# Loads of the adjacency half tiles issued from ScalarE's queue instead of SyncE's

### Which function is being tuned?

```python
Wh = h @ W.T
norms = jnp.linalg.norm(Wh, axis=1, keepdims=True)
sim = Wh @ Wh.T / (norms * norms.T + EPS)
mask = (adj > 0) | jnp.eye(N, dtype=bool)
alpha = jax.nn.softmax(jnp.where(mask, sim, -jnp.inf), axis=1)
x = layernorm(x + alpha @ Wh)
# second layer: mask @ x / max(deg, 1), two linear maps, their combination, relu
x = layernorm(x + L1(x, adj, W_self, b_self, W_nb, b_nb, W_comb, b_comb))
```

### What does the change do?

In the attention stage SyncE no longer waits for a sign operation and no longer issues the adjacency load behind it. ScalarE does both, right behind its own Sign of the same half: it waits until that instruction is complete and starts the DMA of the same half of the next tile on its own queue. The loads ahead of the attention stage stay with SyncE. Buffers, sizes and the number of DMAs are the same.

```diff
@@ -345,9 +345,6 @@
                         load_x(2 * (c - 1) + k // 2)
                     load_ahead(s, c, k)
                     keep_exps(s, c, k)
-                    for tile, r in halves_packed(s, c, k):
-                        if tile < NT - 1:
-                            next_adj(tile, r)
                     for tile in tiles_finished(s, c, k):
                         move_words(tile)
 
@@ -798,6 +795,14 @@
                         high_values(k + 1)
                     for tile, r in halves_packed(s, c, k):
                         take_signs(tile, r)
+                        next_adj(tile, r)
+
+            def next_adj(tile, r):
+
+                if tile < NT - 1:
+                    act.wait_ge(signed, half(tile, r))
+                    act.dma_start(adj_in[:, r, :], adj[(tile + 1) * P:(tile + 2) * P,
+                                                       r * HALF:(r + 1) * HALF]).then_inc(adj_ready[r], 16)
```

### Where does the old version spend its time?

How to read it: one execution, slowest core, us unless ns; L and a number is a source line. 1 busy time by engine, 2 the same in 40 slices (tenths; PEclk the granted TensorE clock), 3 DMA queues, 4 the chain that set the end, 5 groups by cost and what they waited for, 6 DMA issues and landing times.

```text
span 884.6 us, 14952 instructions
## 1 busy us (share of the span) xinstructions
PE 849.1 (96%) x5830; PEld 580.3 (66%) x5830; DVE 617.6 (70%) x1680; ACT 350.7 (40%) x429; POOL 30.2 (3%) x44
## 2 busy tenths in 40 slices
PE   6788999999999999999999989999999999999996
PEld 5664666666667667777777858877455455555585
DVE  2778867786697678778788778798465465465474
ACT  3999767655665546556454533121100000000000
POOL 1110000000000000000000000000000000000000
PEclk9998999999999999999999999999999999999998
DMA  7862999876688798999999999992111011011000
GB/s 270 253 217 83 278 342 286 239 213 205 194 220 232 193 248 188 275 226 237 284 253 247 260 244 202 174 166 34 39 34 45 27 25 47 25 25 48 24 26 24
DMA packets 229030, 147.14 MB, mean 166 GB/s; under 512 B 149728, under 2 KB 220768, under 8 KB 220768
## 3 DMA queue, kind: packets, MB, share of 16 engines
q1 hardware_dynamic: 226896, 144.74, 64.3%
q10 hardware_dynamic: 2064, 1.44, 0.5%
HBM read 76.94 MB, written 33.55 MB: 125 GB/s over the span
## 4 chain that ended last, share of the span: by engine, by line
issue 89%; DVE 4%; ACT 2%; PE 2%; DMA 1%; POOL 1%; SPq 0%; POOLq 0%; DVEq 0%
DVE values L966 1%; DVE mask L890 1%; ACT edges L732 1%; ACT similar L722 1%; PE ps L456 1%; DMA exps_split<-in_x_dram 1%; PE ps L445 1%; DVE exps_split L997 1%; DMA Ph<-in_L_gnn_W_dram 1%; DVE mask L885 1%; ACT square_junk L714 0%; PE ps L469 0%; PE ps L502 0%; DVE Pl L1021 0%; DVE Ph L1021 0%
## 5 line engine op out<-in xcount | busy, mean ns | idle before, releaser
L553 PE MATMUL ps<-values,Ph 128*128 128x257 f16 x1024 | 279.9, 273 | 6.4 <-DVE Pl L1021 3.4
L555 PE MATMUL ps<-values,Ph 128*128 128x256 f16 x1024 | 280.9, 274 | 0.0
L557 PE MATMUL ps<-values,Pl 128*128 128x257 f16 x1024 | 279.2, 273 | 0.0
L529 PE MATMUL ps<-similar 128*128 128x512 f16 x864 | 200.8, 381 | 3.1 <-DVE exps_split L997 2.9
L605 PE MATMUL ps<-mask,values 128*128 128x512 f16 x896 | 195.7, 379 | 0.4 <-DVE mask L919 0.4
L919 DVE TENSOR_SCALAR mask<-words 128x512 uint16<-128x512 uint16 (+1 forms) x544 | 127.9, 280 | 46.7 <-PE ps L605 46.2
L605 PEld LDWEIGHTS ps<-mask,values 128*128 128x128 f16 x896 | 87.6, 98 | 103.6 <-DVE mask L919 0.9
L770 ACT ACTIVATE ps<-ps,exp_bias 128x1024 f32<-128x1024 f32 (+1 forms) x80 | 80.1, 1001 | 170.4 <-PE ps L529 170.3
L529 PEld LDWEIGHTS ps<-similar 128*128 128x128 f16 x864 | 84.3, 98 | 90.7 <-DVE exps_split L997 4.0
L997 DVE TENSOR_TENSOR exps_split<-ps,exps_split 128x1024 f16<-128x1024 f32 (+1 forms) x80 | 89.3, 1116 | 77.8 <-ACT exps_split L779 77.4
L732 ACT ACTIVATE edges<-adj_in,minus_half 128x2048 uint8<-128x2048 int32 x64 | 128.8, 2013 | 29.9 <-DMA adj_in<-in_adj_dram 29.9
(11 more groups left out here) (111 smaller groups left out, 541.6 us busy)
## 6 DMA issues: line engine op xcount, KB each, us to landing
adj_in<-in_adj_dram SPq DMA_DIRECT2D x64, 1024.0 KB, 6.2
kept_exps<-exps_split SPq DMA_DIRECT2D x112, 256.0 KB, 3.8
X<-in_x_dram SPq DMA_DIRECT2D x4, 1024.0 KB, 9.1
out_dram<-similar SPq DMA_DIRECT2D x7, 512.0 KB, 2.9
exps_split<-in_x_dram SPq DMA_DIRECT2D x4, 512.0 KB, 5.0
mirror_in<-in_x_dram SPq DMA_DIRECT2D x4, 512.0 KB, 6.2
mirror_in<-kept_exps SPq DMA_TRANSPOSE x112, 4.4
similar<-values SPq DMA_TRANSPOSE x64, 2.4
```

Of the source, the lines that this page charges most:

```text
L529: last = nc.tensor.matmul(sim_ps[k % 2][:, kk * SW:(kk + 1) * SW], similar[:, hj, d, ds(jb * P, P)], similar[:, hi, d, s * SW:(s + 1) * SW ...
L553: nc.tensor.matmul(out_ps[:, t, 0:D + 1], hi, row[:, 0:D + 1], start=first and kk == 0, stop=False, skip_group_check=True)
L555: nc.tensor.matmul(out_ps[:, t, 0:D], hi, row[:, LOW:LOW + D], start=False, stop=False, skip_group_check=True)
L557: last = nc.tensor.matmul(out_ps[:, t, 0:D + 1], lo, row[:, 0:D + 1], start=False, stop=end and kk == 1, skip_group_check=True)
```

### What were the times without the change?

| what | value |
|---|---|
| median of 3 executions | 881.73 us (880.97 to 882.5) |
| profiled execution, its own time | 886.36 us |
| span in the profile | 884.6 us |
| TensorE matmul busy | 849.1 us, 96% of the span |
| VectorE / ScalarE busy | 617.6 us (70%) / 350.7 us (40%) |
| q1, the queue of SyncE and ScalarE loads, share of 16 engines | 64.3% |
| adjacency loads | 64 of 1024 KB, 6.2 us to landing (median) |

### What happened to the run time?

The edit cost 0.88% of the run time.

The changed kernel takes 891.4 us (median, 887.85 to 901.99) against 881.7 us. The ratio is 1.0088, with a 95% interval of 1.0062 to 1.0114. It is slower, and lies outside the range that was given (875.0 to 885.5). The ratio leaves out the slowest of the four executions (901.99 us), which counts as slow. The profiled execution took 892.67 us, its span is 891.0 us.

The account below looks back on a forecast made before the run. The prediction took TensorE to bound the attention stage and counted half of its missing 4.85 us as gained: 881.7 - 2.4 = 879.3 us, between 875.0 and 885.5.

Parts of the forecast that it names:

- What bounds the stage: Attention stage: TensorE is the bound, busy all 100.00 us from 150 to 250 us, missing 3.57 and 1.28 us from 450 to 600.
- The cap: End of the kernel: at most TensorE's missing 3.57 + 1.28 = 4.85 us from 450 to 600 us can be gained.
- Loads start earlier and ScalarE's waits for adjacency data go: Attention stage: loads right behind the sign start several microseconds earlier, so most of ScalarE's 29.9 us of waiting in 8 places goes.
- ScalarE's added work doesn't reach TensorE: Attention stage: issue and sign wait cost ScalarE an estimated 0.7 us per load, 40 us in all, without reaching TensorE.
- What follows from an earlier load: Late attention stage: VectorE still waits for mirrors, their bytes unchanged, so half of the 4.85 us is gained, 2.4 us.
- the danger: Attention stage: loads beside mirror transposes delay mirrors, 14 x 0.4 = 5.6 us, giving 887 us; slower by over 0.2%: 0.26.

### Why was the prediction wrong?

The prediction was 879.3 us, 0.3% under the time before; the change made the kernel 0.9% slower (891.4 us against 881.7, ratio 1.0088, interval 1.0062 to 1.0114).

**The main cause.** In the late column blocks (s >= 5, about 450 to 550 us) the DMA engines are full (a share of 1.06 to 1.11). There ScalarE's queue lets the 1 MB adjacency loads run beside SyncE's mirrors and stores of exponentials, where before each took its turn in SyncE's order. The stores' median landing there went from 4.0 to 8.2 us, and two that had landed in 4.0 us took 12.0. ScalarE's cast, which waits for them to free its buffer, waited 24.1 us from 450 us on instead of 5.2 (49.3 in all instead of 11.5), and TensorE's missing time from 450 to 550 us grew from 3.57 to 8.28 us. Of its waits there those that come through ScalarE (sums and computed blocks) grew from 2.5 to 7.1 us, those behind mirrors stayed at 1.1. What shows that it is the loads' bytes on the second queue: with ScalarE's queue in s >= 5 alone the kernel took 913.56 us; with each of those loads cut to an eighth of its bytes, and the same waits and issues, 877.6 us; with the same cut and SyncE issuing, 876.78 us. The kernel before took 884.17 us beside the first of these. So the queue costs 29 us at 1 MB by the medians (14 us if the fastest execution, 898.59 us, is taken) and 0.8 us at 128 KB. With ScalarE's queue in s < 5 alone the time was that of the kernel before (883.26 against 884.17 us).

The Trainium skill, page "DMA: Bandwidth & Descriptors", section "Issuing engines are not separate DMA queues", says that DMAs started by different engines run on the same 16 DMA engines and interleave, and that a second issuer saves only issue time. The trace agrees in that no throughput was gained: DMA share 1.06 after and 1.11 before in 450 to 550 us, with 233 and 244 GB/s.

**What bounds the stage: right.** TensorE was taken as the bound, with gaps only late. It is: with the reduced late bytes it is busy for 100.00 of the 100 us from 450 to 550, and the kernel reaches 877 us. The gaps were there to be gained, but fewer bytes gained them, not another queue. The cap was too low, though: the prediction let at most 4.85 us reach the end, the length of the gaps, and fewer bytes gave 7. The granted clock rose from 0.98 to 1.00 in the same stretch, which a sum of gaps leaves out.

**Loads start earlier and ScalarE's waits for adjacency data go: right.** 29.9 us in 8 places went to none.

**ScalarE's added work doesn't reach TensorE: right in substance.** The estimate was 0.7 us for each load. The trace has an issue of 0.33 us and a wait for it that shows as 0.4 to 0.5 us of idle time. The prediction took 62.52 of 100 us for ScalarE's busiest stretch, but from 60 to 150 us it was busy for 69.29 of 90. Still the 43 such loads in s < 5 cost no measurable time, those in s >= 5 cost 0.8 us with an eighth of the bytes, and four issues in place of each late one didn't make that kernel slower (898.07 against 913.56 us). Where a sum was late already, some 0.5 us of this work did reach TensorE, in its gap of 4.00 us. And one run spoke against the step: with SyncE's loads kept and ScalarE waiting for its signs and issuing 54 tiny transfers besides, the kernel took 891.07 us against 884.17. That run loads the DMA engines with transfers of its own, and its loss isn't explained.

**What follows from an earlier load: wrong, the step that failed.** The prediction took the load's sooner start as a gain of half the 4.85 us of gaps and put the delay of the rest of the DMA traffic at nothing, since the mirrors' "bytes are unchanged". It saw the danger only for the mirrors, 14 waits of 0.4 us and 887 us. The mirrors' waits in fact fell, from 18.5 to 9.8 us, though with ScalarE's queue in s >= 5 alone a mirror took 20.7 us to land and 11.8 of TensorE's 17.2 us of waiting stood behind mirrors, so that danger was real. In the change itself it was the stores, which had stood ahead of the load in SyncE's order and now shared the engines with it. The row that told of their weight was in the waits of the kernel before and was passed over: casts waited 11.5 us in 10 places for stores, and each of the two buffers is free for the next cast only when its store is done.

**How the sharing works: shown in part.** From 500 to 503 us q10 moved 98 packets with 0.79 MB and q1 65 packets with 0.03 MB. A queue of 8 KB packets beside one of 512-byte packets took nearly all of the bytes in these 3 us. The Trainium skill, page "DMA: Bandwidth & Descriptors", section "Queues, rings and completion order", says that each DMA engine goes round its queues by packets, where a packet is typically 9 to 17 descriptors. The profile's packets are the single pieces of 8 KB or 512 B and are summed over 16 engines, so 98 against 65 fits taking turns and doesn't test that rule; from 503 to 506 us it was 101 against 898. With loads cut to 2 KB packets in s >= 5 alone the kernel took 898.07 instead of 913.56 us by the medians, but the two profiled executions took 898.85 and 898.59 us, and the stores still took 9.5 us (11.2 with whole loads). So packet size isn't all, and its share of the time isn't settled. Nor do the loads press on the stores alone: when each late load was held back until they had landed, they took 3.2 us, and the kernel still 901.68 us. There one mirror transpose beside two loads took 11.50 us to issue, the stores behind it started late, and ScalarE, which that kernel makes wait for them, kept TensorE waiting for 17.8 us.

**What stays open.** Why the late part alone costs more (29 us by the medians) than the whole change (10 us) isn't known. Its profile, of its fastest execution, has one stall of 10.72 us behind a mirror that took 20.7 us to land, which the whole change's profile lacks. In the profile of the change the stores' path carries the growth of TensorE's late waits, in that of the late part the mirrors' path carries most; what decides between them isn't shown. The 54 tiny transfers from ScalarE's queue came with 7 us over the kernel before, close to the whole change's 10, so a part of the change's loss that doesn't hang on the loads' bytes isn't excluded. Of the profiled span's difference of 6.4 us, 1.7 arise ahead of 100 us (0.6 of them ahead of 80 us, where no load has been moved yet), and 2.0 more at 160 to 180 us, behind casts that waited for stores; with ScalarE's queue in s < 5 alone TensorE missed nothing there.

### What carries over to other kernels?

A queue that issues in order is also a schedule: it keeps a large, patient transfer behind small, urgent ones. Before moving a transfer to another engine's queue, look at the DMA share where it runs. In the column blocks where it was 0.77 to 1.02 the move alone was free, at 1.1 it took the engines from transfers that hold buffers. Look for the waits on a store that must free a buffer as well as for those on loads, however short they are, since they are what grows.

### What did the runs show of the hardware that was not expected?

- Two queues on the same 16 DMA engines didn't share by bytes: in 3 us 0.79 MB went to the queue with 8 KB packets and 0.03 MB to the one with 512-byte packets.
- SyncE's issue of a transposing DMA took 1.25 us in the median of 112, at most 4.90 us in the kernel before, and once 11.50 us beside two 1 MB loads on the other queue. Small stores behind it started that much later.
- A gap of TensorE can cost more than its length. From 520 to 540 us of the run with ScalarE's queue in s >= 5 alone it stood for 10.72 us, and the mean granted clock was 0.74, which would be 1.2 GHz for about half of the time and 2.4 for the rest (an estimate from the mean); with the late bytes cut, it didn't stand and the clock was 1.00.
- Cutting the late adjacency bytes to an eighth gave only some 7 us of 884, on either queue (6.3 and 7.5): by this estimate, full DMA engines cost the kernel before no more than that in its late blocks.
